# A graph network's attention: first rows made inside the last dense chunk, and destination rows loaded by two queues

## The diff under test

In the last chunk of the second layer, at step 8 of its 25 accumulations, the products of the chunk before are made, the moments of tiles 0 to 20 joined, and the ReLU rows of these tiles written into the space of the inverse degrees (`kept_rows`) and not into `H`. Two groups are turned before the last tiles' shift is ready; the turned rows leave PSUM through ScalarE and no longer through VectorE. The tile counts are spread otherwise over the chunks. In attention, from round 2 on, SyncE's queue issues blocks 0 to 7 and ScalarE's queue blocks 8 to 12, behind the exponential of the round two before.

```diff
+BY_SYNC = 8
+WITHIN = 8
...
+                    if within and n == len(order) - 1 and hi == WITHIN:
+                        within()
...
+        def first_rows():
+            next_rows(summed_tiles[-2], kept[-1])
+            A.need(join_moments(0, 21))
+            for tiles in row_groups[:-1]:
+                rowed.append(relu_tiles(tiles, kept_rows))
+
+        drained = aggregate((5, 0, 1, 2, 3, 4, 6), 1, H, [A.now(), A.now()], keep_mean, after=second_products,
+                            within=first_rows)
         tabled = V.now()
-        A.need(T.now())
-        joined = [join_moments(0, 21)]
         next_rows(summed_tiles[-1], kept[-1])
-        joined.append(join_moments(21, NT))
+        varied = rows_variance(21, NT)
+        turned = [turn_tiles(row_groups[n], rowed[n], on_vector=False, src=kept_rows) for n in (0, 1)]
+        root = A.did(A.after(varied).activation(st["sd"][:, 21:NT], st["var"][:, 21:NT], ACT.Sqrt))
+        A.need(rows_shift(21, NT, root))
+        rowed.append(relu_tiles(row_groups[-1], kept_rows))
...
-            for k in range(U):
+            for k in range(BY_SYNC if r > 1 else U):
                 nc.sync.dma_start(win[r % 2][:, k * RW:(k + 1) * RW], xd_t[bass.ds(first[k], P), :]).then_inc(s_win[r % 2], 16)
...
+        def load_other_rows(r):
+            first = nc.values_load_multi_w_load_instructions(
+                d0row[0:1, r, BY_SYNC:U], engines=(ENG.Activation,), min_val=0, max_val=N,
+                skip_runtime_bounds_check_because="a tile's first node, padded to N at most")[1]
+            nc.scalar.wait_ge(edge_n, NPARTS * (r - 1))
+            for k in range(BY_SYNC, U):
+                nc.scalar.dma_start(win[r % 2][:, k * RW:(k + 1) * RW],
+                                    xd_t[bass.ds(first[k - BY_SYNC], P), :]).then_inc(s_win[r % 2], 16)
...
                         rel_columns(r + 1).then_inc(relcol_n, 1)
+                    if r + 2 < IT:
+                        load_other_rows(r + 2)
                 if r:
                     put_sums(r - 1, 1, at)
```

More of the change, by code:

```diff
@@ L588, in join_moments, with relu_tiles, turn_tiles @@
             return rows_shift(lo, hi, m)
-        def relu_tiles(tiles):
+        def relu_tiles(tiles, dst=H):
             for t in tiles:
-                m = A.did(nc.scalar.activation(H[:, t, :], X[:, t, :], ACT.Relu, bias=st["shift"][:, t:t + 1],
+                m = A.did(nc.scalar.activation(dst[:, t, :], X[:, t, :], ACT.Relu, bias=st["shift"][:, t:t + 1],
                                                scale=st["rstd"][:, t:t + 1]))
             return m
-        def turn_tiles(tiles, m, on_vector=True):
+        def turn_tiles(tiles, m, on_vector=True, src=H):
             b = 4 + rot[0] % 4
@@ L602, in turn_tiles @@
             for j, t in enumerate(tiles):
-                m = T.did(nc.tensor.transpose(pb[b][:, j * P:(j + 1) * P], H[:, t, :], ident[:, :]))
+                m = T.did(nc.tensor.transpose(pb[b][:, j * P:(j + 1) * P], src[:, t, :], ident[:, :]))
             if on_vector:
@@ L895, in build, with aggregate @@
         A.need(s_seg.now())
-        def aggregate(order, first, tables, drained, evict, beside=None, after=None, begun={}):
+        def aggregate(order, first, tables, drained, evict, beside=None, after=None, begun={}, within=None):
             for n, c in enumerate(order):
@@ L1004, in while_first @@
                 count_tiles("begun", 2 * n - 1)
+                if n in (2, 4):
+                    count_tiles(("begun", "ended")[n // 4], 10)
         def while_second(n):
[L1007 to L1012, removed]
+            if n < 5:
+                count_tiles("ended", 2 * n)
+                count_tiles("ended", 2 * n + 1)
         T.need(summed)
@@ L1113, in second_products @@
             while_second(n)
-            if n:
+            if 0 < n < CHUNKS - 1:
                 next_rows(summed_tiles[n - 1], kept[n - 1])
-        drained = aggregate((5, 0, 1, 2, 3, 4, 6), 1, H, [A.now(), A.now()], keep_mean, after=second_products)
+        row_groups = [list(range(g, min(g + 4, 20))) for g in range(0, 20, 4)] + [[20], [21, 22, 23, 24]]
+        rowed = []
+        kept_rows = invdeg.rearrange("p (t d) -> p t d", d=P)
+        assert 21 * P <= DST * (CHUNKS - 1)
+        def first_rows():
[5 more added lines that the diff above has]
+                            within=first_rows)
         tabled = V.now()
-        A.need(T.now())
-        joined = [join_moments(0, 21)]
         next_rows(summed_tiles[-1], kept[-1])
-        joined.append(join_moments(21, NT))
+        varied = rows_variance(21, NT)
[3 more added lines that the diff above has]
+        rowed.append(relu_tiles(row_groups[-1], kept_rows))
         V.need(T.now())
@@ L1179, in build @@
         stores = {7: 0, 15: 8, 20: 16, 24: 21}
[L1180 to L1187, removed]
+        for n in range(len(row_groups) + 1):
+            if 1 < n < len(row_groups):
+                turned.append(turn_tiles(row_groups[n], rowed[n], on_vector=False, src=kept_rows))
             if n:
-                node_rows(four[n - 1], turned[n - 1])
+                node_rows(row_groups[n - 1], turned[n - 1])
         V.did(V.after().tensor_tensor(pairnode[:, :], paircol[:, :], below["begun"][:, :], ALU.subtract))
@@ L1392, in put_sums @@
                                      ACT.Copy).then_inc(out_n, 1)
+        def load_other_rows(r):
[6 more added lines that the diff above has]
+                                    xd_t[bass.ds(first[k - BY_SYNC], P), :]).then_inc(s_win[r % 2], 16)
         def move_rounds():
-            A.need(wiped)
+            A.need(wiped, tables_stored)
             positive_part(0, 0)
@@ L1499, in weigh_rounds @@
                     turned_hots(r, j)
-            V.did(V.after().tensor_tensor(H[:, :, :], H[:, :, :],
+            V.did(V.after().tensor_tensor(H[:, :, :], kept_rows[:, :, :],
                                           bfull["L2_bias_out"][:, :].unsqueeze(1).to_broadcast([P, NT, P]), ALU.add))
```

## What the kernel has to compute

```python
h = relu(layernorm(x)); x = x + L1(h)          # two mean aggregations with dense products
h = relu(layernorm(x))
xs = (h @ W_src + b_src); xd = (h @ W_dst + b_dst)
e = xs[src] + xd[dst]                           # per edge, 8 heads of 16
e = where(e >= 0, e, 0.2 * e)
logits = einsum('ehc,hc->eh', e, att)
alpha = segment_softmax(logits, dst)
out = segment_sum(xs[src] * alpha, dst)
x = x + gelu(layernorm(out + bias_out + h))
...
```

## Baseline

| | |
|---|---|
| time, median of 3 | 4965.83 us (4954.83 to 4970.09) |
| profiled execution: time, span | 4960.06 us, 4958.8 us |
| PE, PEld busy | 3156.1 us (64%), 2086.8 us (42%) |
| DVE, ACT, POOL busy | 1907.7 us (38%), 713.2 us (14%), 2348.5 us (47%) |
| in the chain that ended last | POOL 30%, PE 22%, issue 22%, SPq 9%, unknown queue 9%, DVE 5% |

### One profiled run, no edit

How to read it: one execution, slowest core, us unless ns; L and a number is a source line. 1 busy time by engine, 2 the same in 40 slices (tenths; PEclk the granted TensorE clock), 3 DMA queues, 4 the chain that set the end, 5 groups by cost and what they waited for, 6 DMA issues and landing times.

```text
span 4958.8 us, 42393 instructions
## 1 busy us (share of the span) xinstructions
PE 3156.1 (64%) x12143; PEld 2086.8 (42%) x12143; DVE 1907.7 (38%) x4184; ACT 713.2 (14%) x1952; POOL 2348.5 (47%) x2464
## 2 busy tenths in 40 slices
PE   7889999556666566566656555555557555555554
PEld 5665555344444444444433333333333333333333
DVE  7667755555555555555561111111112111111111
ACT  4450100122222222222240000000001000000000
POOL 2000000444444444444315666666664666666665
PEclk8889999787778877777875555555557555555555
DMA  5657454333333333333222111111113111111111
GB/s 185 266 246 324 191 214 203 95 73 73 72 75 75 73 69 73 72 72 74 61 83 71 47 47 47 45 47 47 47 46 135 47 45 47 47 47 45 47 47 53
DMA packets 237686, 456.13 MB, mean 92 GB/s; under 512 B 64662, under 2 KB 184404, under 8 KB 232220
## 3 DMA queue, kind: packets, MB, share of 16 engines
q1 hardware_dynamic: 159676, 291.46, 16.5%
q0 software_dynamic: 77792, 161.98, 13.2%
HBM read 336.69 MB, written 116.52 MB: 91 GB/s over the span
## 4 chain that ended last, share of the span: by engine, by line
POOL 30%; PE 22%; issue 22%; SPq 9%; another core or an unknown queue 9%; DVE 5%; DMA 2%; ACT 2%; ACTq 0%; DVEq 0%; POOLq 0%
POOL edge_buffers L651 30%; PE sums L906 8%; SPq L1262 7%; PE sums L798 3%; PE sums L793 2%; PE sums L1291 2%; PE sums L1761 2%; PE sums L1294 1%; SPq L1252 1%; PE sums L1369 1%; DVE round_buffers L1474 1%; DVE round_buffers L1432 1%; PE sums L809 1%; DVE positive L1443 1%
## 5 line engine op out<-in xcount | busy, mean ns | idle before, releaser
L651 POOL DMA_INDIRECT edge_buffers<-rel_table,relidx x1612 | 1528.9, 948 | 838.8 <-issue 478.4
L679 PE MATMUL sums<-edge_buffers 128*128 128x128 f32 x3224 | 1235.4, 486 | 1006.2 <-DMA edge_buffers<-rel_table,relidx 725.8
L679 PEld LDWEIGHTS sums<-edge_buffers 128*128 128x128 f32 x3224 | 803.1, 308 | 1441.8 <-issue 1441.2
L1247 POOL DMA_INDIRECT round_buffers<-xs_t,srcs x806 | 762.8, 946 | 1110.9 <-DVE round_buffers L1452 569.1
L662 DVE TENSOR_SCALAR edge_buffers<-iota,rel 128x128 f32<-128x128 f32 x1612 | 329.0, 297 | 1895.9 <-remote 1343.8
L1309 PE MATMUL sums<-rel_rows,one_row 1*128 1x416 f16 x248 | 101.3, 409 | 459.5 <-DVE round_buffers L1432 352.8
L1432 DVE TENSOR_SCALAR round_buffers<-sums,pair_column 128x416 f32<-128x416 f32 x248 | 160.2, 646 | 465.0 <-remote 357.0
L710 ACT ACTIVATE trio<-sums,c_L_b 128x256 f32<-128x256 f32 (+1 forms) x16 | 8.0, 500 | 2285.6 <-PE sums L685 2249.3
L1294 PEld LDWEIGHTS sums<-round_buffers 128*128 128x128 f32 x1612 | 294.1, 235 | 99.9 <-issue 86.9
L1291 PE MATMUL sums<-round_buffers,ident 128*128 128x408 f32 x620 | 326.8, 616 | 0.0
L1391 ACT ACTIVATE trio<-sums 128x128 f32 x806 | 224.3, 278 | 707.9 <-remote 394.0
(11 more groups left out here) (329 smaller groups left out, 3015.4 us busy)
## 6 DMA issues: line engine op xcount, KB each, us to landing
round_buffers<-xd_t SPq DMA_DIRECT2D x806, 68.0 KB
adj_chunk<-adj SPq DMA_DIRECT2D x9, 5600.0 KB, 16.6
chunk_and_window<-adj SPq DMA_DIRECT2D x9, 5600.0 KB, 15.9
adj<-adj_window SPq DMA_DIRECT2D x11, 3850.0 KB, 11.6
adj<-chunk_and_window SPq DMA_DIRECT2D x10, 3850.0 KB, 12.4
edge_buffers<-rel_table,relidx POOLq DMA_INDIRECT x1612
rel_table<-table_stages SPq DMA_DIRECT2D x50, 512.0 KB, 2.6
round_buffers<-xs_t,srcs POOLq DMA_INDIRECT x806
```

Of the source, the lines that this page charges most:

```text
L651: nc.gpsimd.indirect_dma_start(slot(t), None, table[:, :], bass.IndirectOffsetOnAxis(ap=index[:, t:t + 1], axis=0)).then_inc(slot_sem(t), 16)
L679: added = nc.tensor.matmul(sums[:, bass.ds(place[k], P)], slot(t), round_hots(i)[:, k, :], start=False, stop=False)
L1247: nc.gpsimd.indirect_dma_start(rows[r % RING][:, k * RW:(k + 1) * RW], None, xs_t[:, :], bass.IndirectOffsetOnAxis(ap=srcs[:, t:t + 1], ax ...
```

## Timing with the edit

The kernel now needs 1.2% more time.

| | before | after |
|---|---|---|
| time, median | 4966.01 us (4954.83 to 4973.3, 6 runs) | 5025.89 us (5013.51 to 5037.34, 6 runs) |
| ratio to before | | 1.0119, 95% interval 1.0105 to 1.0133 |
| profiled execution: time, span | 4960.06, 4958.8 us | 5025.99, 5024.7 us |
| first and last start of the one-hot comparison | 949.7, 2481.1 us | 939.2, 2547.4 us |
| one attention round, mean of 61 | 25.10 us | 26.36 us |

The kernel is 60 us slower by the medians. In the two profiled executions, attention begins 10.5 us earlier and its rounds are 1.26 us longer, which over 61 rounds is 77 us; the difference, 66 us, is that of the two spans.

The account below looks back on a forecast made before the run. The prediction took SyncE's block issue to lie in a loop as long as the attention round, with VectorE's loop closing almost as late. From 4966 us it took 110 us for the rounds and 6 us for the handover: 4850 us, range 4690 to 5000.

Parts of the forecast that it names:

- the handover: Before attention: the first rows' ReLU moves out of the handover, so products with the node weights start about 6 us earlier.
- the issue of the blocks lies in a loop as long as the round: Attention, SyncE's queue: thirteen blocks, flags, registers, relation rows, then edge sums that allow the next blocks, claimed to fill the round.
- The 6.3 us that the shorter issue was to free: SyncE's queue in an attention round: eight blocks at the same rate take 10.2 us, 6.3 us less than thirteen.
- the stillness behind the one-hot comparison: Attention: VectorE stands still 7.34 us, ScalarE 6.50 us; shrinks if from SyncE's issue, stays if from GpSimd's gathers.
- the likeliest case: Attention round taken as likeliest: 23.3 us, 1.8 us less, 110 us over 61 rounds.
- VectorE's loop without the stillness: VectorE's work in an attention round: 17.4 us, or 20 to 23.5 us with ScalarE's issue in it.
- ScalarE's issue would fall into time in which it idles: Attention, behind ScalarE's exponential: five blocks at 0.6 to 1.3 us each, 3 to 6 us, partly in idle time.
- The other side: Attention: stillness stays, ScalarE's issues and register loads delay positive parts and stores by 2 us a round: 5082 us; slower 0.22.

## Afterwards

### Why the prediction was wrong

It said 4850 us, in a range of 4690 to 5000 us, and faster; measured were 5025.89 us, 1.19% slower.

**Main cause.** ScalarE's five block loads, issued directly behind its exponential, cost 66 us: with the same eight blocks on SyncE's queue and these five loaded by nobody the kernel took 4959.73 us. They lengthen the round of attention from 25.3 to 26.4 us, and they buy nothing, since SyncE's issue was not what set the round.

**What sets the round.** It has three pieces in a row: GpSimd's burst of thirteen gathers; the time from the burst's end until VectorE, which has stood still behind its one-hot comparison, is released; and the time from there (softmax, first logits, messages) to the next burst. Without the five loads these are 15.9, 1.39 and 8.35 us (the last two are means over 55 rounds; the few in which VectorE doesn't stand still at the burst's end are left out); with them they are 15.9, 2.32 and 8.46 us (54 rounds). So most of the loss, 0.9 us of 1.1 us a round, is the later release.

**Right: the handover.** The prediction took 6 us for first rows made inside the last chunk. With this half alone the kernel took 4958.56 us beside 4969.16 us, a ratio of 0.9987 (0.9978 to 0.9997): 6.5 us by the ratio, 10.6 us by the medians.

**Wrong, the step that failed first: "the issue of the blocks lies in a loop as long as the round".** The chain of waits ran through SyncE's queue, and the order of starts in one round was read as a loop: blocks, relation rows, edge sums, next blocks. The links were there, but one had slack: between 1000 and 2200 us TensorE's weight loads waited 21 times and 23.3 us in all for relation rows, 0.5 us a round. With eight blocks in place of thirteen the queue waited longer for the edge sums (a median of 11.5 us in place of 5.8 us from relation rows to next blocks) and nothing else changed: 4959.73 us, against 4958.56 us with all thirteen on the queue. The 6.3 us that the shorter issue was to free were never on the path. They weren't all freed either: eight blocks took 11.80 us and not 10.2 us, as the issues aren't evenly spaced. The last three of the thirteen, which fall behind the gathers, start 0.5 us apart, where the mean was 1.27 us. In the Trainium skill, the page "DMA: Bandwidth & Descriptors", section "Issuing engines are not separate DMA queues", says that starting DMAs on several engines at once saves only the sequencer's time to start them. The trace agrees: SyncE's issue fell from 16.55 to 11.80 us, and the round did not.

**Wrong: that the stillness behind the one-hot comparison would give way.** The prediction held two readings of it, SyncE's issue or GpSimd's gathers, and priced the likeliest case mostly by the first. It is the second. With five gathers of thirteen left out the round fell from 26.36 to 20.00 us, close to the 6.25 us that they take, while all blocks were still loaded. The trace of the kernel before already said so: in all 57 of its rounds whose comparison starts within the gathers VectorE resumed between 0.4 us ahead of the last gather's end and 2.5 us behind it. The prediction also put VectorE's loop without the stillness at 17.4 us; its rows give 17.8 us (25.10 less 7.34), which changes little.

**Wrong: that ScalarE's issue would fall into time in which it idles, at little cost.** It does fall there: in a typical round the issues run from 1.9 to 7.3 us behind the comparison's start, and ScalarE's next work comes at 10.2 us. Yet in three rounds of four VectorE is released a median of 2.42 us behind the last gather, where it was 1.03 us before, a difference of 1.39 us. Loads of 16 rows in place of 128 keep it (2.39 us, 5019.99 us), and copies of ScalarE without any load bring it too (2.38 us). In the rest of the rounds the exponential comes only after the gathers, and the issue stands in ScalarE's order before a positive part that VectorE needs ahead of its messages. In ten rounds between 1000 and 2400 us VectorE waited over 1 us there, 1.2 us as a median, and in none of the kernel before; this is the smaller part of the loss. So an engine's idle time was priced as free, though filling it moved the signals that another engine waits for.

**The other side, as the prediction drew it**, had this outcome in its form (the stillness stays, ScalarE's issues delay what is behind them) and 2 us a round; measured were 1.26 us. Its means, later positive parts and stores of sums, account for little of that. It was given 0.22, less than the gain, though the stillness already ended with the gathers.

**Left open.** Why the release comes later isn't settled. Among rounds whose exponential starts before the gathers' end, ScalarE's next store of sums, which waits for TensorE as well, came ahead of that end in 46 of 49 before; with the five loads behind the exponential in 3 of 45. That speaks for ScalarE's occupation, but an idle ScalarE is no cure. With the issues moved to the end of its round it waited without work, its store came ahead in 1 of 43, and VectorE was released 2.4 to 2.6 us behind the gathers in all 55 such rounds; the kernel took 5046.24 us. In that kernel the comparison started a median of 6.7 us ahead of the gathers' end and not 9.4 us. In the kernel before, the nine rounds in which it started less than 6.7 us ahead were released a median of 2.43 us behind. So where the comparison falls in the burst matters too. No run varies that alone, and none shows by what path the signals are held up.

### What to carry to other kernels

Before a queue's issue is shortened, find its slack: how long the engine that it feeds waits for it (here 0.5 us a round), and not only that the queue's links close a loop. Take one suspect away altogether (loads left out, gathers left out) before another engine is given its work; here two such runs priced both ends, 0 and 6.4 us a round. Split the round into the pieces that follow each other on the path: a wait beside the gathers, as the 2.25 us for a positive part with the issues at the end of ScalarE's round, does not add its length to the round. And an engine's idle stretch is free only where what ends it doesn't move when it is filled.

### What the runs showed of the hardware

While GpSimd's indirect gathers ran beside block loads of SyncE's queue, TensorE's signals reached their waiters up to 9.7 us late: the product that ends at 1865.16 us (start 1864.64, 0.52 us) released VectorE at 1874.86 us. The distance from the last gather's end to this release takes few values, 0.7 us apart: in the kernel before mostly -0.4, 0.3, 1.0, 1.7 or 2.4 us, in the change 2.4 us in most rounds and 1.7 us in the rest but one. In the same stretch the queue instructions of SyncE and ScalarE, register operations among them, take steps of 0.70 us. Here are the instructions of ScalarE's load line in the change, with ns min/median/max: a register operation takes 37 ns as a rule and up to 711 ns.

```profile
L1412 ACTq FUSED_REGOPS  x300: 4/37/711, 939.3 to 2510.5; - x150
L1412 ACTq MOVE round_buffers<-xd_t x300: 4/29/717, 939.3 to 2510.5; - x150
L1412 ACTq DMA_DIRECT2D round_buffers<-xd_t x300: 3/339/1447, 939.4 to 2511.9; - x150
```

The five issues take 5.37 us within the gathers and 2.32 us at the end of ScalarE's round, where the gathers begin only 1.15 us after them (issues from 1864.63 us, gathers from 1865.78 us), and their size makes no difference: 5.39 us for 16 rows each.
